# A width-3 convolution over 1024 channels computed by minimal filtering: four half-width products for two outputs, with mixed weights made by GpSimd

**Trace summary.** One profiled execution on the slowest core, in us unless ns is written; L12 is line 12 of the kernel. 1 busy time (PEld: TensorE's weight loads), 2 busy tenths in 40 slices (PEclk: granted clock), 3 DMA queues, 4 the chain that ended last, 5 costly groups with the idle time before them and its releaser, 6 DMA issues.

```text
span 2756.0 us, 42437 instructions
## 1 busy us (share of the span) xinstructions
PE 2644.8 (96%) x15334; PEld 2109.2 (77%) x15334; DVE 2014.9 (73%) x3060; ACT 1453.7 (53%) x2983; POOL 1405.1 (51%) x1018
## 2 busy tenths in 40 slices
PE   6999999999999899999989999999999998999998
PEld 4788888888887677767867888888888776787686
DVE  4899999999993443354788999999999825423547
ACT  5655555555555442274475555555555554323833
POOL 3566667666760144443355666666666502443532
PEclk9999999999999999999999999999999999999999
DMA  3344444444443322212524444444444442232043
GB/s 104 134 150 149 150 150 149 150 150 149 150 135 121 96 88 84 84 43 88 170 83 152 148 155 148 147 149 155 148 146 149 128 135 86 84 84 84 2 145 119
DMA packets 159182, 340.57 MB, mean 124 GB/s; under 512 B 19200, under 2 KB 20992, under 8 KB 158464
## 3 DMA queue, kind: packets, MB, share of 16 engines
q1 hardware_dynamic: 152064, 327.22, 36.7%
q10 hardware_dynamic: 6912, 10.64, 1.1%
HBM read 334.78 MB, written 3.01 MB: 123 GB/s over the span
## 4 chain that ended last, share of the span: by engine, by line
PE 80%; DVE 12%; ACT 4%; issue 3%; POOL 0%; DMA 0%; ACTq 0%; DVEq 0%
PE ps L337 14%; PE ps L339 13%; PE ps L338 13%; PE ps L1009 4%; PE ps L1031 4%; PE ps L1033 4%; PE ps L1032 4%; PE ps L1421 3%; PE ps L1422 3%; PE ps L997 3%; PE ps L1014 3%; PE ps L985 2%; DVE ps L1209 2%; DVE s_tok L1263 2%; PE ps L1776 1%
## 5 line engine op out<-in xcount | busy, mean ns | idle before, releaser
L454 POOL TENSOR_TENSOR w_lo<-raw,w_hi 128x512 fp32r<-128x512 f32 x576 | 846.4, 1478 | 653.5 <-ACT w_hi L447 652.9
L447 ACT ACTIVATE w_hi<-raw 128x512 fp32r<-128x512 f32 (+1 forms) x688 | 430.4, 627 | 523.1 <-PE ps L339 272.4
L337 PE MATMUL ps<-xl,w_hi 128*128 128x512 f32 x1472 | 597.6, 406 | 19.0 <-DVE BT L645 7.7
L339 PE MATMUL ps<-xh,w_hi 128*128 128x512 f32 x1472 | 577.3, 392 | 0.0
L338 PE MATMUL ps<-xh,w_lo 128*128 128x512 f32 x1472 | 576.0, 391 | 0.0
L1209 DVE TENSOR_TENSOR_SCAN ps<-eL,ident 128x512 f32<-128x512 f32 x256 | 458.4, 1791 | 0.5
L1118 ACT ACTIVATE Xd<-Xk,to_end 128x64 f32<-128x64 f32 x768 | 222.1, 338 | 356.2 <-DVE Xk L1201 356.2
L1321 POOL TENSOR_TENSOR yacc<-yacc,ysq 128x512 f32<-128x512 f32 x112 | 145.0, 1294 | 432.9 <-ACT ysq L1137 432.9
L337 PEld LDWEIGHTS ps<-xl,w_hi 128*128 128x128 f32 x1472 | 277.9, 189 | 83.8 <-issue 11.5
L339 PEld LDWEIGHTS ps<-xh,w_hi 128*128 128x128 f32 x1472 | 277.6, 189 | 61.7
L338 PEld LDWEIGHTS ps<-xh,w_lo 128*128 128x128 f32 x1472 | 278.6, 189 | 56.2 <-issue 3.3
(11 more groups left out here) (237 smaller groups left out, 4790.2 us busy)
## 6 DMA issues: line engine op xcount, KB each, us to landing
raw<-in_wf SPq DMA_DIRECT2D x576, 256.0 KB, 4.1
eL<-step_decay SPq DMA_DIRECT2D x128, 512.0 KB, 4.1
eC<-chunk_decay SPq DMA_DIRECT2D x128, 384.0 KB, 4.5
raw<-in_wi SPq DMA_DIRECT2D x168, 256.0 KB, 2.7
q_scale<-in_q_scales SPq DMA_DIRECT2D x56, 256.0 KB, 3.6
xn<-in_x ACTq DMA_DIRECT2D x2, 1024.0 KB, 6.0
fx<-in_x ACTq DMA_DIRECT2D x2, 1024.0 KB, 4.9
out_x<-xo ACTq DMA_DIRECT2D x8, 256.0 KB, 2.5
```

The costliest lines, as they stand in the source:

```text
L337: pe.matmul(out, hi, xlo, start=first, stop=False)
L339: return pe.matmul(out, hi, xhi, start=False, stop=last)
L447: act.activation(m.w_hi[:, n % RING, :], src, ACT.Copy).then_inc(s.hi_ready, 1)
L454: pool.tensor_tensor(m.w_lo[:, n % RING, :], src, m.w_hi[:, n % RING, :].bitcast(F32), ALU.subtract).then_inc(s.lo_ready, 1)
```

**Starting point.**

| What | Value |
|---|---|
| Median of 3 runs | 2757.24 us (2757.14 to 2758.68) |
| The profiled execution, own time | 2757.76 us |
| Its span | 2756.0 us |
| Granted TensorE clock, mean | 0.987 |
| TensorE busy | 2644.8 us (96%) |
| VectorE busy | 2014.9 us (73%) |
| ScalarE busy | 1453.7 us (53%) |
| GpSimd busy | 1405.1 us (51%) |
| Chain that ended last | TensorE 80%, VectorE 12%, ScalarE 4% |

**Reference program.**

```python
def _causal_conv1d(x, w, b, groups):
    y = jax.lax.conv_general_dilated(x.transpose(0, 2, 1), w, window_strides=(1,), padding=[(w.shape[-1] - 1, 0)], feature_group_count=groups, dimension_numbers=('NCH', 'OIH', 'NCH'))
    return (y + b[None, :, None]).transpose(0, 2, 1)
...
q = _causal_conv1d(_causal_conv1d(q, qc1_w, qc1_b, N_HEADS), qc2_w, qc2_b, 1)
k = _causal_conv1d(_causal_conv1d(k, kc1_w, kc1_b, N_KV), kc2_w, kc2_b, 1)
...
q = q.reshape(B, S, N_HEADS, HEAD_DIM) + 0.5 * k_mean[:, :, None, :]
...
x = x + s * g        # after layer 0: a Mamba-2 scan s and a feed-forward g
xn = _layernorm(x, axis=-1)
s = _L1_attn_ref(xn, ...)
g = _silu(_L1_ffn_ref(xn, ...))
x = x + s * g
```

**Modification.** Two outputs of a three-tap filter, at even and odd time, need six products; here they come from four. With q1 the first convolution's output, its input is turned into four arrays of half width: even minus next even, next odd minus odd, odd plus next even, next even minus odd. They are multiplied with the first tap, the last tap, and two mixes of all taps. The two outer products go straight to the even and the odd outputs; half of the third is added to both, and half of the fourth is added to the even and taken from the odd ones. An output tile is now 32 matrices (8 input tiles by 4 products), which makes 96 matmuls of 256 columns, and 8 weight tiles in place of 6.

The mixes are made once. During the first batch's scan the sync engine loads three tap tiles for each of 16 jobs, GpSimd makes three operations of 128x512 on them, and two mixed tiles are stored to DRAM; both batches read them from there. In the first convolution the key tiles now go first, and a weight tile holds the three matrices of one output tile and an empty one (10 tiles in place of 8). VectorE makes three of the four arrays and their low parts, GpSimd the fourth, ScalarE the high parts. VectorE puts the outputs together in four operations where it had one.

```diff
-N_QKV, N_C1, N_C2, N_KC2, N_WO = 12, 8, 48, 4, 8
+N_QKV, N_C1, N_C2, N_KC2, N_WO = 12, 10, 64, 4, 8
...
+    m.mixed = nc.dram_tensor("mixed", (N_C2 // 2, P, 512), F32, kind="Internal").ap()
...
+            m.taps = sb("taps", [P, 2, TAPS, 512], scope=inner)
...
-            m.qph = sb("qph", [P, MQ, T + 2], F32R, inner)
-            m.qpl = sb("qpl", [P, MQ, T + 2], F32R, inner)
-            m.q1h = sb("q1h", [P, MQ, T + 2], F32R, inner)
-            m.q1l = sb("q1l", [P, MQ, T + 2], F32R, inner)
+            m.qp = sb("qp", [P, MQ, 2, T + 2], F32R, inner)
+            m.qph, m.qpl = m.qp[:, :, 0, :], m.qp[:, :, 1, :]
+            m.v_first = sb("v_first", [P, MQ // 2 * V_COLS], F32R, inner)
+            m.v_second = m.qp[:, :, :, :].rearrange("p i h t -> p (i h t)")
             m.k1h = sb("k1h", [P, MK, T + 2], F32R, inner)
             m.k1l = sb("k1l", [P, MK, T + 2], F32R, inner)
-            m.qb = sb("qb", [P, 2, T], scope=inner)
-            m.qsq = sb("qsq", [P, 2, T], scope=inner)
+            m.qb_qsq = sb("qb_qsq", [P, 4, T], scope=inner)
+            m.qb, m.qsq = m.qb_qsq[:, 0:2, :], m.qb_qsq[:, 2:4, :]
+            m.q1 = m.qb_qsq[:, :, :].rearrange("p (i two) t -> p i (two t)", two=2)
...
+def mixed_no(job, part):
+    mt, kh = divmod(job, 2)
+    return mt * 4 + part * 2 + kh
+
+
+def c2_source(m, k):
+
+    mt, r = divmod(k, C2_PER)
+    u, kh = divmod(r, 2)
+    if u < 2:
+        return m.A["wf"][WF_C2 + mt * 6 + (0, 2)[u] * 2 + kh]
+    return m.mixed[mt * 4 + (u - 2) * 2 + kh]
+
+
+def mix_at(b, o, behind):
+
+    if b or not o.new or not (0 <= o.n0 + o.k - behind < TAPS * N_MIX):
+        return None
+    return divmod(o.n0 + o.k - behind, TAPS)
...
+        job = mix_at(b, o, 10)
+        if job and job[1] == 0:
+            act.wait_ge(s.mixed_ready, (job[0] + 1) * TAPS)
+            for part, place in ((0, 2), (1, 1)):
+                act.dma_start(m.mixed[mixed_no(job[0], part)], m.taps[:, job[0] % 2, place, :]).then_inc(s.mixed_stored, 16)
...
+    def mix(job, part):
+
+        g = m.taps[:, job % 2, :, :]
+        if part == 0:
+            pool.wait_ge(s.taps_loaded[job % 2], (job // 2 + 1) * TAPS * 16)
+            ins = pool.tensor_tensor(g[:, 0, :], g[:, 0, :], g[:, 2, :], ALU.add)
+        elif part == 1:
+            pool.wait_ge(s.mixed_ready, job * TAPS + 1)
+            ins = pool.tensor_tensor(g[:, 2, :], g[:, 0, :], g[:, 1, :], ALU.add)
+        else:
+            pool.wait_ge(s.mixed_ready, job * TAPS + 2)
+            ins = pool.tensor_tensor(g[:, 1, :], g[:, 0, :], g[:, 1, :], ALU.subtract)
+        ins.then_inc(s.mixed_ready, 1)
...
+        job = mix_at(b, o, 7)
+        if job:
+            mix(*job)
...
+    def taps(job, tap):
+
+        if tap == 0 and job < 2:
+            sp.wait_ge(s.g_masked, (b + 1) * G)
+            sp.wait_ge(s.bt_copied, (b + 1) * G)
+        elif tap == 0:
+            sp.wait_ge(s.mixed_stored, (job - 1) * 32)
+        mt, kh = divmod(job, 2)
+        sp.dma_start(m.taps[:, job % 2, tap, :], m.A["wf"][WF_C2 + mt * 6 + tap * 2 + kh]).then_inc(s.taps_loaded[job % 2], 16)
...
+def v_part(m, t, u, lo=0):
+
+    half = m.v_first if t < MQ // 2 else m.v_second
+    at = t % (MQ // 2) * V_COLS + lo * 4 * VT + u * VT
+    return half[:, at:at + VT]
+
+
+def v_all(m, t, lo):
+    half = m.v_first if t < MQ // 2 else m.v_second
+    at = t % (MQ // 2) * V_COLS + lo * 4 * VT
+    return half[:, at:at + 4 * VT]
+
+
+def v_full(m, t, u=None):
+
+    flat = m.qf[:, :, :].rearrange("p i t -> p (i t)")
+    at = t % 4 * 4 * VT
+    return flat[:, at:at + 4 * VT] if u is None else flat[:, at + u * VT:at + (u + 1) * VT]
+
+
+def c2_banks(t):
+
+    return 2 * (t % 2), 2 * (t % 2) + 1, B_V + t % 2
...
+        elif 4 <= i < 4 + MK:
+            pe.wait_ge(s.c1_lo, b * MK + (i - 3))
+        elif i >= 4 + MK:
+            pe.wait_ge(s.q1_ready, b * MQ + (i - 3 - MK))
+        xh, xl, t = (m.kph, m.kpl, i) if i < MK else (m.qph, m.qpl, i - MK)
+        tile_split(pe, s, at, A_C1 + i)
         for k in range(TAPS):
-            x = TAPS * i + k
-            if x % 4 == 0:
-                tile_split(pe, s, at, A_C1 + x // 4)
-            hi, lo = w_part(m, A_C1 + x // 4, x % 4)
+            hi, lo = w_part(m, A_C1 + i, k)
             mm = split3(pe, m.ps[:, i % 4, :], hi, lo, padded(xh, t, k), padded(xl, t, k), k == 0, k == TAPS - 1)
-            if x % 4 == 3 or x == TAPS * NF - 1:
-                mm.then_inc(s.w_used, 1)
...
-    def conv_q(o, f):
-
-
-        out = m.ps[:, B_CV + f, :]
-        first_n = A_C2 + C2_PER * f
-        for x in range(MQ * TAPS):
-            if x % 4 == 0:
-                tile_split(pe, s, o.at, first_n + x // 4)
-            hi, lo = w_part(m, first_n + x // 4, x % 4)
-            t, k = divmod(x, TAPS)
-            mm = split3(pe, out, hi, lo, padded(m.q1h, t, k), padded(m.q1l, t, k), x == 0, x == MQ * TAPS - 1)
-            if x % 4 == 3:
-                mm.then_inc(s.w_used, 1)
-            if x == 7:
-                norm(o.f + (f - 1), (f - 1) % 2)
+    def conv_q(t):
+
+
+        for x in range(C2_PER):
+            u, kh = divmod(x, 2)
+            n = A_C2 + C2_PER * t + x
+            out = m.ps[:, c2_banks(t)[max(u - 1, 0)], (VT if u == 1 else 0):(T if u == 1 else VT)]
+            tile_split(pe, s, at, n)
+            for k in range(4):
+                kt = 4 * kh + k
+                if t == 0 and u == 0:
+                    pe.wait_ge(s.v_lo, b * MQ + (kt + 1))
+                hi, lo = w_part(m, n, k)
+                mm = split3(pe, out, hi, lo, v_part(m, kt, u), v_part(m, kt, u, 1), kt == 0, kt == MQ - 1)
+            mm.then_inc(s.w_used, 1)
+            if x == 3:
+                norm(row + MK + t - 1, (t - 1) % 2)
...
+    for t in range(MQ):
+        pe.wait_ge(s.qb_ready, row + MK + t - 1)
+        conv_q(t)
...
+    def v_high(t):
+
+        act.wait_ge(s.v_dve, b * MQ + (t + 1))
+        act.wait_ge(s.v_pool, b * MQ + (t + 1))
+        act.activation(v_all(m, t, 0), v_full(m, t), ACT.Copy).then_inc(s.v_hi, 1)
+
+    for i in range(N_C1):
+        act.wait_ge(s.w_used, at.tiles + (A_C1 + i + 1 + RING))
+        t = i - MK
+        if t < 0:
+            act.activation(padded(m.k1h, i, PAD), m.ps[:, i % 4, :], ACT.Identity,
+                           bias=m.att_b[:, MQ + i:MQ + i + 1]).then_inc(s.c1_hi, 1)
+        else:
+            if t >= 2:
+                act.wait_ge(s.v_dve, b * MQ + (t - 1))
+                act.wait_ge(s.v_pool, b * MQ + (t - 1))
+            act.activation(m.q1[:, t % 2, PAD:PAD + T], m.ps[:, i % 4, :], ACT.Identity,
+                           bias=m.att_b[:, t:t + 1]).then_inc(s.q1_ready, 1)
+        make_hi(act, m, s, at, A_C1 + i + RING)
+        if i < 2:
+
+            act.wait_ge(s.mean_mm, b * 2 + (i + 1))
+            act.activation((m.nn, m.k_mean)[i][:, :], m.ps[:, (B_QMEAN, B_KMEAN)[i], :], ACT.Copy).then_inc(s.mean_copied, 1)
+        if t >= 2:
+            v_high(t - 2)
+    for t in (MQ - 2, MQ - 1):
+        v_high(t)
     act.activation(m.causal_r[:, :], m.causal[:, :], ACT.Copy).then_inc(s.mask_ready, 1)
...
+    def differences(t):
+
+        dve.wait_ge(s.q1_ready, b * MQ + (t + 1))
+        if t >= 4:
+            dve.wait_ge(s.v_lo, b * MQ + (t - 3))
+        even, odd = (m.q1[:, t % 2, k:k + T:2] for k in range(2))
+        next_even, next_odd = (m.q1[:, t % 2, k:k + T:2] for k in range(2, 4))
+        for u, x, y in ((0, even, next_even), (1, next_odd, odd), (3, next_even, odd)):
+            ins = dve.tensor_tensor(v_full(m, t, u), x, y, ALU.subtract)
+        ins.then_inc(s.v_dve, 1)
+
+    def v_low(t):
+
+        dve.wait_ge(s.v_hi, b * MQ + (t + 1))
+        dve.tensor_tensor(v_all(m, t, 1), v_full(m, t), v_all(m, t, 0).bitcast(F32), ALU.subtract
+                          ).then_inc(s.v_lo, 1)
+
+    for t in range(MQ + 3):
+        if t < MQ:
+            differences(t)
+        if t >= 3:
+            v_low(t - 3)
...
+    def halves(t):
+        return m.qb[:, t % 2, :].rearrange("p (n two) -> p two n", two=2)
+
+    def outer_parts(t):
+
+        dve.wait_ge(s.w_used, at.tiles + (A_C2 + C2_PER * t + C2_PER // 2 + RING))
+        dve.wait_ge(s.qsq_ready, row + MK + t - 1)
+        dve.scalar_tensor_tensor(halves(t), m.ps[:, c2_banks(t)[0], :].rearrange("p (two n) -> p two n", two=2),
+                                 m.att_b[:, NF + MK + t:NF + MK + t + 1],
+                                 m.k_mean[:, :].rearrange("p (n two) -> p two n", two=2), ALU.add, ALU.add).then_inc(s.half_out, 1)
+
+    def inner_parts(t):
+
+        sums, differences = (m.ps[:, bank, 0:VT] for bank in c2_banks(t)[1:])
+        dve.wait_ge(s.w_used, at.tiles + (A_C2 + C2_PER * t + 6 + RING))
+        dve.wait_ge(s.half_out, (b * MQ + t) * 2 + 1)
+        dve.scalar_tensor_tensor(halves(t), sums.unsqueeze(1).to_broadcast([P, 2, VT]), 0.5, halves(t),
+                                 ALU.mult, ALU.add).then_inc(s.half_out, 1)
```

(104 more changed lines are left out.)

**Predicted.** The prediction took the second query convolution to be bound by TensorE. From 2757 us it took 67 for the convolution, added 26 for building the inputs and 10 for mixing: 2726 us, range 2692 to 2765 us.

**Outcome.** Change in run time: +0.6%.

The changed kernel took 2773.66 us (median of 4 runs, 2771.91 to 2775.97) against 2757.96 us for the kernel before. The ratio is 1.006, 95% interval 1.0047 to 1.0072: slower by 0.6%. The profiled span is 2770.6 us, and the mean granted clock of TensorE 0.974 where it was 0.987.

The account below looks back on a forecast made before the run.

Parts of the forecast that it names:

- a faster convolution: Second query convolution: matmuls of 256 columns at 0.12 to 0.13 us, 4.8 us less per tile, 14 tiles, 67 us removed.
- the building of its four inputs: During the first convolution: VectorE's differences and low parts beside GpSimd add 13 us in a batch, 26 us in all.
- the mixing of the weights in the first scan: First scan: 48 more GpSimd operations make some VectorE scans wait, most goes into slack; 10 us charged.
- GpSimd's eight low parts: Second query convolution: eight of 1.3 us, 10.4 us, just fit in the 13.8 us of a tile.
- The prediction's strongest way to be slower: First scan: every added GpSimd operation delays a VectorE scan by 1.3 us, 62 us, about 2778 us; slower overall 0.20.

**Why the prediction was wrong.**

It forecast 2726 us, faster, within 2692 to 2765 us; the kernel took 2773.66 us. The sum had three terms: a faster convolution, the building of its four inputs, and the mixing of the weights in the first scan. The third failed.

**The convolution: right, a little too careful.** It took 0.12 to 0.13 us for a matmul of 256 columns with a weight tile of its own, half of 0.233 us or a little more, and so 4.8 us off the 18.54 us of an output tile, in 14 of 16 tiles: 67 us. Measured were 0.119 us and a period of 13.16 us. Those 14 tiles, from the first norm of the queries to the last, gave 39.4 us in the first batch and 39.3 us in the second, 79 us in all. GpSimd's eight low parts fitted, as forecast: it was busy for 71.5 of those 88.2 us, and TensorE for 88.1.

**The building of the four inputs: the size right, the account only in part.** It charged 13 us for each batch, because VectorE operations with both inputs in SBUF seem to wait for GpSimd's. Measured were 14.1 and 13.6 us. In the first batch the path was in VectorE's differences and low parts from 1059 to 1085 us, and a difference took 0.41 us at best and 0.83 us in the median; but up to the keys' first norm this cost 8.8 us. The other 5.3 us came behind it, between that norm and the first query tile's, which the prediction put at nothing: the chain has there the high and the low part of a weight tile and twelve matmuls, where before the norm followed at once on ScalarE's squares. The granted clock of the stage was 0.93 where it was 1.00, and its share was not measured apart. So the 13 us came out near by some luck. The Trainium skill, "SBUF — State Buffer", section "SBUF: two separate sides", calls the port pair of VectorE and GpSimd an exclusive lock that the first to start holds for its whole instruction; it names VectorE operations with two SBUF inputs, against GpSimd operations that read SBUF. The trace fits that: the differences vary between 0.41 and 1.52 us for one shape.

The two terms together: with the convolution new and the mixing taken out of the scan altogether, the kernel took 2705.98 us, 51.7 us less than before. The stretches give 78.7 - 27.8 = 50.9 us, and the prediction's two terms 41 us.

**The mixing in the first scan: here it failed.** The prediction charged 10 us, all of it for GpSimd's 48 added operations, and nothing for the waits that the mixing puts into the other engines' programs. The first scan became 67.5 us longer. For GpSimd's share the 10 us were right. With the sync engine's wait moved out of the way, the kernel with the 48 operations took 2715.09 us and the one without them 2704.98 us. The prediction's strongest way to be slower was that each of the 48 operations delays VectorE by its whole length, 62 us, which gives 2778 us. That lies near the measured 2773.66 us by chance, for it names the wrong engine: with the 48 operations left out and all else as changed the kernel still took 2770.05 us.

**The main cause is a wait that the prediction did not look at.** The sync engine issues every load of the scan in program order. The change put in that program a wait for the store of the mixed weights of the job before last, because two tap buffers are used in turn. That store is issued by ScalarE in the very step in which the sync engine reaches the wait. So, 14 times in the first scan, the sync engine stands until the store has landed, and the load of the next step's decays, which has nothing to do with the mixing, goes out late. In one such place it was issued at 499.99 us and landed 4.55 us later; TensorE stood for 3.16 us until 507.20 us, and its next matmuls of 512 columns took 0.43 us in place of 0.25 us or less. VectorE waited 57.2 us in all for these loads. From 219 to 741 us TensorE stood for 47.0 us where it had stood for 4.9 us, and its granted clock was 0.95 where it was 1.00. With the same wait moved to the second of the three tap loads, one step later, all loads, stores and GpSimd operations kept, the kernel took 2715.09 us: 58.6 us less than the changed kernel, and 1.5% faster than the one before. The place of that one wait turns a gain of 42.6 us into a loss. How the 58.6 us divide between TensorE's standing and its slower clock no run separates. With the wait moved it stood for 5.9 us in those 522 us; an estimate from that is 41 us of standing, and the rest, about 17 us, would be the clock's.

**Could it have been read from the diff?** Yes. A job starts every 3 steps of the scan. Job j is stored in step 3j+10 (`mix_at(b, o, 10)` in ScalarE's program) and loads its first tap in step 3j+4 (`mix_at(b, o, 4)` in the sync engine's). So job j+2 loads its first tap in step 3(j+2)+4 = 3j+10, in which job j is stored. A wait for something that another engine does in the same step is a wait to the end of that step. And the slack ahead of the wait was small, because `eL` has two buffers and is loaded only when the scan before has been made.

**What the added traffic cost: nothing that shows.** Leaving out GpSimd's operations but keeping the loads and stores (with the wait moved, 2704.98 us) is no slower than leaving out all (2705.98 us), though the DMA engines moved 371 MB in the one and 350 MB in the other.

**What to carry to other kernels.**

Before a background job is added to the program of the engine that issues the loads, look at each of its waits and ask in which step the other engine does what is waited for. If it is the same step, the loads that follow in that program can be late by the rest of the step and a landing time, as the decays were here, whatever the job's own urgency. Put such a wait a step later, before the first load that really overwrites what is being stored. How long the issuing engine waits is not the cost: here it was 318 us, and with the wait moved, and one for GpSimd in its old place, still 262 us with none of the loss. What costs is the wait of a compute engine for a load behind it.

An added operation on an engine with idle time is priced by what it makes its neighbour wait for: here 62 us of GpSimd's time lengthened VectorE's scans by 29 us and the kernel by 10 us.

**What the runs showed of the hardware.**

An fp32r matmul of 256 columns with its own weight tile keeps pace at 0.119 us, very near half the 0.233 us of one with 512 columns. Halving the columns and multiplying the count of weight loads by 96/72 cost next to nothing beyond the columns themselves.

A stall cost TensorE more than the time it stood. From 219 to 741 us of the first scan the granted clock was 0.95 with fourteen stalls of some 4 us of VectorE's waiting, and 1.00 with the wait moved. After a gap of 3.16 us in TensorE's work, matmuls of 512 columns stood 0.43 us on the path in place of 0.23 us, five in a row, then went back:

```profile
510.42 0.43 PE ps L1072
510.84 0.25 PE ps L1073
511.09 0.23 PE ps L1071
```
